# Four GCN passes: each output product and its bias product issued twice into the same PSUM bank

**Profiler page.** The page is one execution under the profiler, slowest core; times in us unless marked ns, Lnnn a source line. Parts: engine busy times, 40 slices in busy tenths (PEclk is TensorE's granted clock), DMA queues, the critical chain, the costliest instruction groups (busy, mean ns, idle before and its releaser), DMA issues. The chain is left out here.

```text
span 6750.5 us, 115728 instructions
## 1 busy us (share of the span) xinstructions
PE 4686.1 (69%) x18917; PEld 3081.0 (46%) x18917; DVE 4865.4 (72%) x13184; ACT 3139.2 (47%) x7268; POOL 4027.7 (60%) x3943
## 2 busy tenths in 40 slices
PE   0999100099989988887887888799998888850000
PEld 0677100066656655555555666444445666640000
DVE  2899655488867768887887888777775555547777
ACT  0344333233345544443445777522225666644445
POOL 0777566477756647766774555544444666675554
PEclk9999555555555655555556777799995555555555
DMA  5555699844467768776777999655554555557776
GB/s 173 146 151 152 159 173 162 139 99 102 102 168 195 198 167 196 199 193 166 196 197 228 305 304 307 208 154 154 154 151 89 98 98 97 98 94 188 187 188 169
DMA packets 1204223, 1131.44 MB, mean 168 GB/s; under 512 B 142993, under 2 KB 921077, under 8 KB 1203454
## 3 DMA queue, kind: packets, MB, share of 16 engines
q1 hardware_dynamic: 575444, 588.66, 29.9%
q0 software_dynamic: 169344, 257.95, 23.6%
q10 hardware_dynamic: 459312, 283.66, 13.7%
HBM read 752.50 MB, written 391.32 MB: 169 GB/s over the span
## 5 line engine op out<-in xcount | busy, mean ns | idle before, releaser
L348 POOL DMA_INDIRECT gat<-t_h,pos_i x1176 | 1136.1, 966 | 588.7 <-issue 308.2
L1188 PE MATMUL ps<-gcn_w,scn 128*128 128x128 f32 x3136 | 1180.3, 479 | 116.1 <-DVE scn L1318 102.0
L1188 PEld LDWEIGHTS ps<-gcn_w,scn 128*128 128x128 f32 x3136 | 779.5, 304 | 343.2 <-issue 191.3
L1806 POOL DMA_INDIRECT t_acc<-dev,sidx x392 | 615.2, 1569 | 386.6 <-ACT dev L1946 263.3
L1256 ACT ACTIVATE res<-ps,ndst 128x128 f32<-128x128 f32 x1568 | 448.6, 370 | 507.0 <-PE ps L1190 506.5
L348 POOL DMA_INDIRECT gat<-t_res,pos_i x392 | 369.8, 943 | 384.3 <-PE ps L1647 259.0
L348 POOL DMA_INDIRECT gat<-t_x1e,dpt_i x392 | 370.0, 944 | 333.2 <-DVE lrg L1552 201.9
L348 POOL DMA_INDIRECT gat<-t_res,endp_i x392 | 369.9, 944 | 302.6 <-ACT ps L2116 202.7
L1318 DVE TENSOR_TENSOR_SCAN scn<-mask,scn,ps 128x512 f32<-128x512 f32 (+1 forms) x388 | 495.7, 1278 | 72.4 <-DVE ps L1314 68.8
L348 POOL DMA_INDIRECT gat<-t_agg,endp_i x392 | 381.1, 972 | 246.5 <-issue 111.5
L1166 PE MATMUL ps<-ident,sml 128*4 128x128 f32 x196 | 57.3, 395 | 655.8 <-DVE pos_i L1296 653.3
(11 more groups left out here) (285 smaller groups left out, 11655.0 us busy)
## 6 DMA issues: line engine op xcount, KB each, us to landing
t_h<-res ACTq DMA_DIRECT2D x392, 256.0 KB
lrg<-t_h SPq DMA_DIRECT2D x392, 256.0 KB
t_acc<-zer SPq DMA_DIRECT2D x294, 256.0 KB
brd<-r_ns SPq DMA_DIRECT2D x294, 256.0 KB
lrg<-t_acc SPq DMA_DIRECT2D x294, 256.0 KB, 5.0
lrg<-e_src SPq DMA_DIRECT2D x196, 256.0 KB, 7.5
t_res<-dev ACTq DMA_DIRECT2D x196, 256.0 KB
lrg<-t_res SPq DMA_DIRECT2D x196, 256.0 KB, 3.1
```

What stands on the lines that cost most here:

```text
L348: pool.indirect_dma_start(gat[:, c.lap, t, 0:width], None, table, bass.IndirectOffsetOnAxis(ap=index[:, at:at + 1], axis=0))\
L1188: pe.matmul(ps[4 + slot][:, t * P:(t + 1) * P], scn[:, slot, t * P:(t + 1) * P], gcn_w[:, l, :], start=True, stop=False)
L1806: pool.indirect_dma_start(t_acc[lane], bass.IndirectOffsetOnAxis(ap=sidx[:, at:at + 1], axis=0), summed_rows[:, k % RING, t, :], None, com ...
```

**Timings so far.**

| quantity | value |
|---|---|
| median time of three runs | 6759.48 us |
| the profiled execution's time | 6752.06 us |
| span of that execution | 6750.5 us |
| TensorE busy (share of the span) | 4686.1 us (69%) |
| VectorE busy | 4865.4 us (72%) |
| GpSimd busy | 4027.7 us (60%) |
| ScalarE busy | 3139.2 us (47%) |
| products at line 1188, TensorE busy | 1180.3 us, 3136 instructions |
| bias products at line 1190, TensorE busy | 436.6 us, 1568 instructions |

**Reference program.**

```python
def _L1_gnn_ref(x, src, dst, Ws, bs, gammas, betas, lin1_w, lin1_b):
    ...
    for i in range(N_LAYERS):
        m = h * norm_src
        agg = jax.ops.segment_sum(m[src], dst, num_segments=n)
        h = agg * norm_dst
        h = jax.nn.relu(h @ Ws[i] + bs[i])
        mu = jnp.mean(h, axis=0)
        var = jnp.var(h, axis=0)
        h = (h - mu) * jax.lax.rsqrt(var + BN_EPS) * gammas[i] + betas[i]
        h = jax.nn.relu(h)
        xs.append(h)
    x_jk = jnp.max(jnp.stack(xs, axis=0), axis=0)
    out = jax.nn.relu(x_jk @ lin1_w + lin1_b)
    return out
```

**Modification.** The loop over the four tiles of a chunk runs eight times, so that each tile's product (start=True) and its bias product are issued, and then, after the fourth tile, all of them once more over the same addresses. The second round overwrites the first with the same values. The signal to ScalarE is given after the last.

```diff
@@ -1184,7 +1184,8 @@
                         if not early_chunk(k):
                             pe.wait_ge(act_r.sem, act_r.at(k - 1))
                         hold(pe, "pe")
-                        for t in range(TPC):
+                        for i in range(2 * TPC):
+                            t = i % TPC
                             pe.matmul(ps[4 + slot][:, t * P:(t + 1) * P], scn[:, slot, t * P:(t + 1) * P],
                                       gcn_w[:, l, :], start=True, stop=False)
                             mm = pe.matmul(ps[4 + slot][:, t * P:(t + 1) * P], sq9[:, slot, t * P:(t + 1) * P],
```

**Predicted.** TensorE was taken to bound every chunk: 1474 us of added pairs, less 209 us of idle time, left 1265 us; with the clock, passes gained 330, 380, 295 and 297, about 1300 us. Predicted 8060 us, range 7800 to 8120.

**Outcome.** The kernel now needs 18.4% more time.

The changed kernel takes 8002.79 us (median of four runs, 7997.83 to 8009.86) beside 6756.31 us of the kernel before on the same chip: a ratio of 1.1843, 95% interval 1.1822 to 1.1864, or 1246 us more. The profiled execution has a span of 8008.3 us against 6750.5. TensorE is busy 6108.5 us (4686.1 before), VectorE 4871.2 (4865.4), ScalarE 3139.3 (3139.2). Only TensorE has more to do.

The account below looks back on a forecast made before the run.

Parts of the forecast that it names:

- 0.94 us for a pair and 3.76 us for a chunk: TensorE's queue in the four passes: four added tiles per chunk, 368 us a pass, 1474 us over all passes.
- TensorE would hold every chunk: In the passes, the added work makes TensorE the bound of every chunk: 540 + 368 against 428 us of VectorE.
- 209 us of idle time: TensorE's idle time in the four passes, 38, 27, 73 and 71 us, takes up added work, leaving 1265 us.
- Passes 2 and 3 were forecast at 295 and 297 more: Both passes stay at a granted clock of 0.50 and grow by 295 and 297 us.
- pass 0 was forecast at 330: Pass 0 stays at a granted clock of 0.50 and grows by 330 us.
- VectorE holds a chunk at about 5.5 us: Last two passes before the change: VectorE, next busiest at 413 to 449 us, sets the chunk time (540 / 98).
- the 1300 us: Sum of the growth expected over the four passes, about 1300 us.
- a TensorE without gaps stays at 0.50: Passes 0, 2 and 3: closing the gaps does not by itself bring the higher clock; +330, +295 and +297 us.
- The rival it named: With gaps gone TensorE gets 2.4 GHz for good, VectorE holds the chunk, about 6755 us; chance within 0.2%: 0.05.
- 380 us: Pass 1's growth as its clock falls from 0.59: +437 wholly at 0.50, +346 at a mean of 0.55, +380 taken.

**Why the prediction was right.**

Main cause of the measured outcome: in each of 392 chunks TensorE got four more pairs of an f32 product and a bf16 bias product, 0.94 us each at a granted clock of 0.50 (1.2 GHz), 3.76 us a chunk or 1474 us in all; TensorE became the only bound of the passes (busy 800.00 us of 800 in the last), and a chunk of that pass went from 5.43 to 8.26 us. Of the 1474 us, 169 went into idle time of TensorE, and its busy time grew by 1424 us only, another 50 less; the kernel took 1246 us more. That the amount of work alone does not make this price was shown on the chip: the same doubled matmuls, with products and bias products in groups of four, took 6726.23 us beside 6728.28 of the kernel before, at clocks of 0.79 to 0.87 in the passes. The order is the larger part: at 1.2 GHz four alternating pairs take 3.76 us, four grouped ones 2.44, and at 2.4 GHz 1.41. That the clock has its part too was shown by eight more products per chunk, back to back, ahead of the alternating pairs: the clock rose to between 0.90 and 0.97, and the kernel, with more work, stood 726 us over the kernel before in place of 1246.

Point by point:

- The prediction took 0.94 us for a pair and 3.76 us for a chunk from the spacing of starts. Right: the changed kernel's pairs start 0.94 us apart. The four passes grew by 340.8, 355.4, 280.3 and 278.1 us.
- It said that TensorE would hold every chunk and its idle time be used up. Right in the changed kernel. It credited 209 us of idle time, and 1474 less 1254.6 (the sum over the passes) is 219. That the two agree so well is in part luck. Over whole passes idle time fell by 169 us, and busy time grew by 1424 us and not 1474, which the prediction had no term for. In passes 2 and 3 it grew by 337 us each and not 368: a first pair that had waited took 0.92 us in the kernel before (3302.12 to 3303.04), directly behind the transposes it takes 0.78 (4405.96 to 4406.74), and the transposes, 1.11 us long when a wait follows, are followed by a product after 0.90. Passes 2 and 3 were forecast at 295 and 297 more and came to 280 and 278; pass 0 was forecast at 330 and came to 341. The credit is not general either: with one tile more per chunk instead of four, the same reckoning gave 149 us and the chip 225, because every second chunk waited for ScalarE to read the bank.
- It said that VectorE holds a chunk at about 5.5 us in the last two passes before the change. This did not bear out. With the products grouped and nothing doubled, VectorE had the same work, and chunks of the last pass came 5.10 us apart in place of 5.43. In the kernel before each engine waits for another in turn (in pass 2 ScalarE 155.6 us for the last bias product, VectorE 47.8 us for ScalarE, TensorE 44.5 us for the scan), and TensorE's own pairs are part of that round. No term of the 1300 us rests on this step, so it did no harm.
- It said that a TensorE without gaps stays at 0.50 in passes 0, 2 and 3. Right: 0.50 in all three. It argued from stretches of the same alternating work, and said nothing of why such work stays at 0.50. The rival it named, 2.4 GHz for good and about 6755 us, did not come in the changed kernel. But its mechanism is real. With both rounds kept but grouped the kernel took 6726.23 us, with the products doubled and the bias products not 6775.56. What decides is not that the gaps close but what fills them.
- In pass 1 it expected the clock to fall from 0.59 to between 0.50 and 0.55, and took 380 us. The clock fell to 0.52, the pass grew by 355.4: the term a little too large. By the prediction's own reckoning a mean of 0.52 would have cost 398 us, so here too the pass grew by less than that reckoning gives.
- The sum was 1300 us, measured 1246; 8060 us forecast, 8002.79 measured, inside the range of 7800 to 8120.

The Trainium skill, on the page "TensorE: Matmul & The Clock Gate" under "Why this matters for your kernels", advises to keep TensorE continuously busy in order to have the full clock. By that rule the changed kernel would have had 2.4 GHz in every pass; the trace differs, with 840.00 us busy of 840 in pass 0 at a granted clock of 0.50, and the measurement decides. (Busy is what the profile counts, with modelled ends of matmuls; it does not show that TensorE computed all that time.) With 392 us busy of 505, in the kernel that doubles the products alone, the clock was 0.93.

What stays open is what in the alternation makes a pair take 0.94 us where a grouped tile takes 0.61 (2.44 / 4) at the same clock: the change of type, the nine rows of the bias product, or the accumulation into the address just written. No run took these apart, nor do they show what it is in this sequence that keeps the granted clock at 0.50. In the timeline the load of the bias product's weights starts with that product itself (4407.47), and the load for the next product with that one, 0.21 us later; that shows loads that are not hidden, not why.

**What to carry to other kernels.**

Price added matmuls by the distance between starts in the same sequence and at the same clock, never by their count or busy time: here the second round cost 1246 us in one order and 122 us in another. A TensorE that reads as full can be full of short alternating instructions at half clock; before such a kernel is called bound by its matmuls, put the products of a chunk together and then the bias products, which alone took 1.9% off this one. Idle time of the engine is a credit only as far as nobody else's answer ends it.

**What the runs showed of the hardware that was not expected.**

- A TensorE busy without a gap for 840 us kept the granted clock of 0.50 when it alternated f32 products and nine-row bf16 products. The same work in groups ran at 0.79 to 0.87 in spite of gaps of about 1.5 us in most chunks.
- Added work can shorten a kernel: eight more f32 products per chunk in front of the alternating pairs raised the clock in the passes to 0.9 and above, and the kernel stood 726 us over the kernel before in place of 1246.
- Alternating costs at both levels: four tiles take 3.76 us against 2.44 grouped at 1.2 GHz, and 4 x 0.57 = 2.3 us against 1.41 at 2.4 GHz.
- Writing the same PSUM addresses again 3.76 us later costs nothing: passes 2 and 3 took 836.3 and 834.9 us with a spare bank, 836.2 and 835.1 us without.
